# Two tiles of 64 bytes in an allocation: where an MLP's weights lie beside its one-hot rows

## The chip, the cores and the metric

The kernel runs on the 8 NeuronCores of one Trainium2 chip, each with its own share of the batch and the same program. The metric is the device time of the slowest core in microseconds (us). Each core has TensorE (matmuls, its weight loads shown as a row of their own, PEld), VectorE (DVE), ScalarE (ACT), GpSimd (POOL), SyncE (SP) and 16 DMA engines.

## The reference

A batch of 4096 rows of 48 category numbers goes through a multi-layer perceptron with batch norm in inference form:

```python
oh = one_hot(z, 48).reshape(4096, 48 * 48)          # 4096 x 2304
x = relu(bn(oh @ w1.T + b1))                        # 512 features
x = relu(bn(x @ w2.T + b2))                         # 256 features
for i in range(2):
    h = relu(bn(x @ rw1[i].T + rb1[i]))
    h = bn(h @ rw2[i].T + rb2[i])
    x = relu(h + x)
return (x @ wout.T + bout).reshape(-1)
```

All values are float32.

## The kernel before, in words

Each core takes 512 rows of the batch. Features lie on the 128 partitions, the 512 batch rows along the free dimension, so a matmul takes a block of weights as the stationary operand and activations as the moving rows, 512 (or 256, 128) columns at a time.

Layer one has 2304 inputs, which are 18 chunks of 128. For each chunk VectorE builds the one-hot rows (`make_onehot`, L406) by comparing a spread copy of the category numbers with a category per partition; they are float32r, 512 columns, and go round 9 slots of the tile `onehot`. The chunk's weights arrive by DMA in `w1_raw` and are split in two float32r parts: ScalarE writes the rounded part to `w1_hi` (L348, L352) and VectorE the remainder to `w1_lo` (L414). TensorE multiplies the one-hot rows by both, in four blocks of 128 output features: 18 x 2 x 4 = 144 matmuls (`fc1_product`, L213), summed in four PSUM banks. The last three chunks are taken block by block, so that the four sums end one after the other. Nine DMAs of 1, 1, 1, 1, 2, 3, 3, 3 and 3 chunks bring the weights, in the order of the SyncE queue, behind the category numbers (`z_rows`); the dense weights follow them.

The dense layers (w2 and four 256 x 256 layers, L261, L273) run in plain float32 with weights of the tile `dense_w` and moving rows of `h1`, `x0` to `x2`, `hid0`, `hid1`, each layer in two halves of the batch, the last in a half and two quarters. The trace shows each of their matmuls as two passes, each with its weight load. The output layer (L280) is one column of weights. Before layer one TensorE runs six bfloat16 matmuls on constants (L286), three that spread the category numbers (L290), and two fillers (L218).

The tiles in SBUF are allocated in the order of the lines L89 to L116. A tile starts where the last one ends, rounded up to 32 bytes per partition; the first of the kernel's own starts at byte 16,512 of a partition. From the shapes follow the starts: 

| tile | start before | modulo 128 | start after | modulo 128 |
|---|---|---|---|---|
| w1_raw | 16,512 | 0 | 16,576 | 64 |
| w1_hi | 53,376 | 0 | 53,440 | 64 |
| w1_lo | 90,240 | 0 | 90,304 | 64 |
| dense_w | 127,104 | 0 | 127,168 | 64 |
| bn_scale | 139,840 | 64 | 139,904 | 0 |
| z_rows | 140,224 | 64 | 140,288 | 0 |
| z_exact | 142,272 | 64 | 142,336 | 0 |
| pick | 144,832 | 64 | 144,896 | 0 |
| onehot | 145,600 | 64 | 145,728 | 64 |
| h1 | 164,032 | 64 | 164,160 | 64 |
| x0, x1, x2, hid0, hid1, presum0, presum1 | from 172,224 | 64 | from 172,352 | 64 |

Every block of weights that a matmul reads starts at a multiple of 512 bytes from its tile's start, every slot of rows at a multiple of 2,048, half and quarter slices at 1,024 and 512, so the residue of the tile is that of each of its operands.

Of the kernel before, what the change touches and what calls it, by code (L numbers as in the profile page):

```python
# [12 lines left out]
P = 128  # L13
# [12 lines left out]
CHUNKS = GROUPS * CGROUPS  # L26
M1, M2 = HD1 // P, HD2 // P
SLOTS = 9

TAIL_START = CHUNKS - 3  # L30

# [45 lines left out]
def mlp_kernel(nc, z_t, w1_t, dense_t, bn_vectors, wout_t, bout, y):  # L77
    with ExitStack() as ctx:
        def sb(name, shape, dt=F32):
            return ctx.enter_context(nc.sbuf_tensor(name, shape, dt))  # L80
# [5 lines left out]
            return ctx.enter_context(nc.semaphore(name))  # L86


        w1_raw = sb("w1_raw", [P, CHUNKS, HD1])  # L89
        w1_hi = sb("w1_hi", [P, CHUNKS, HD1], F32R)  # L90
        w1_lo = sb("w1_lo", [P, CHUNKS, HD1], F32R)
# [16 lines left out]

        pick_index = sb("pick_index", [P, GROUPS, CG, NG], I32)
        pick = sb("pick", [P, GROUPS, CG, NG], BF16)  # L110
        onehot = sb("onehot", [P, SLOTS, TB], F32R)
        h1 = sb("h1", [P, M1, TB])
        x = [sb(f"x{i}", [P, M2, TB]) for i in range(BLOCKS + 1)]
# [96 lines left out]
        def _(pe):  # L210
            def fc1_product(m, k, w, first, last):
                cols = slice(m * P, (m + 1) * P)
                return nc.tensor.matmul(fc1_ps[m][:, :], w[:, k, cols], onehot[:, k % SLOTS, :],  # L213
                                        start=first, stop=last)
# [183 lines left out]
        def _(dve):  # L398
            def make_onehot(k):
                g, cg = divmod(k, CGROUPS)  # L400
                if cg == 0:
                    dve.wait_ge(z_spread, g + 1)
                if k >= SLOTS:

                    dve.wait_ge(onehot_used, k - SLOTS + 1)
                nc.vector.tensor_scalar(onehot[:, k % SLOTS, :], z_ps[g][:, :],  # L406
                                        cats[:, cg:cg + 1], None,
# [129 lines left out]
```

## Time and profile before

| | us |
|---|---|
| median of 3 runs | 64.73 (64.72 to 65.1) |
| the profiled execution | 65.28 |
| its span on the slowest core, core 3 | 63.5 |
| spans of the eight cores | 61.9 to 63.5 |
| TensorE busy on core 3 | 60.7 (96%) |
| VectorE busy | 31.4 (49%) |
| ScalarE busy | 26.2 (41%) |

The time of the profiled execution is its own: the span of the slowest core and what lies around it, and it is not the median of the other runs. Busy times are unions of intervals that overlap, so that a busy TensorE can still be slower or faster; the pace of its matmuls is read from the starts of successive ones.

### The profile page before, as it was taken

The numbers are of one execution on the slowest core, as the hardware profiler recorded it, in microseconds if no ns is written. First come the engines' busy times: TensorE is split into PE (matmuls) and PEld (weight loads), VectorE is DVE, ScalarE is ACT, GpSimd is POOL, SyncE is SP. The second block draws the span as 40 slices with busy tenths as digits, with TensorE's granted clock in tenths as the row PEclk, the third lists the DMA queues.
The fourth block names the chain that finished last, engine by engine and source line by source line (L and its number), as shares of the span: only waits on it lengthen the run. The fifth ranks groups of instructions, "written<-read, shape, count | busy, mean of one in ns | idle before, by whom it ended". The sixth has DMA issues, their size and how long they took to land.

```text
span 63.5 us, 763 instructions; the slowest of 8 cores (61.9 to 63.5 us)
## 1 busy us (share of the span) xinstructions
PE 60.7 (96%) x275; PEld 48.5 (76%) x275; DVE 31.4 (49%) x66; ACT 26.2 (41%) x51; POOL 1.3 (2%) x7
## 2 busy tenths in 40 slices
PE   5999999999999999999999999999999999999970
PEld 1237888888888888888888888888888888889940
DVE  3648399999999999997300000000000055003870
ACT  5340664497582700000000445414066635852970
POOL 6200000000000000000000000000000000000000
PEclk9999999999999999999999999999999999999999
DMA  0595999998999960000000000000000000000000
GB/s 0 178 151 161 341 334 341 333 306 294 310 360 352 317 276 0 0 0 10 0 0 0 0 0 0 0 0 0 0 0 0 10 0 0 0 0 0 0 0 1
DMA packets 1801, 6.47 MB, mean 102 GB/s; under 512 B 468, under 2 KB 470, under 8 KB 1670
## 3 DMA queue, kind: packets, MB, share of 16 engines
q1 hardware_dynamic: 1796, 6.43, 32.8%
q8 instruction: 2, 0.03, 0.2%
q14 instruction: 1, 0.01, 0.0%
q10 hardware_dynamic: 2, 0.00, 0.0%
HBM read 6.43 MB, written 0.00 MB: 101 GB/s over the span
## 4 chain that ended last, share of the span: by engine, by line
PE 96%; DVE 1%; issue 0%
PE fc_ps L213 54%; PE fc_ps L261 14%; PE even_ps L261 11%; PE odd_ps L261 5%; PE odd_ps L286 4%; PE odd_ps L273 1%; PE fc_ps L273 1%; PE even_ps L290 1%; PE fc_ps L280 1%; PE odd_ps L218 1%; PE odd_ps L290 1%; DVE y_row L488 1%; PE even_ps L280 1%
## 5 line engine op out<-in xcount | busy, mean ns | idle before, releaser
L213 PE MATMUL fc_ps<-onehot,w_hi 128*128 128x512 f32 x72 | 22.3, 406 | 0.0
L213 PE MATMUL fc_ps<-onehot,w_lo 128*128 128x512 f32 x72 | 22.1, 404 | 0.0
L213 PEld LDWEIGHTS fc_ps<-onehot,w_hi 128*128 128x128 f32 x72 | 13.9, 195 | 3.3
L213 PEld LDWEIGHTS fc_ps<-onehot,w_lo 128*128 128x128 f32 x72 | 13.9, 193 | 3.3
L474 DVE SCALAR_TENSOR_TENSOR presum<-even_ps,bn_scale,x 128x256 f32<-128x256 f32 x4 | 1.8, 484 | 24.8 <-PE even_ps L261 24.8
L414 DVE TENSOR_TENSOR w_lo<-w_raw,w_hi 128x512 fp32r<-128x512 f32 (+1 forms) x21 | 12.4, 602 | 1.3 <-ACT w_hi L348 1.3
L352 ACT ACTIVATE w_hi<-w_raw 128x512 fp32r<-128x512 f32 x15 | 8.5, 622 | 5.0 <-DMA w_raw<-w_t 5.0
L406 DVE TENSOR_SCALAR onehot<-even_ps,cats 128x512 fp32r<-128x512 f32 x12 | 8.9, 741 | 0.8 <-PE even_ps L290 0.8
L338 ACT ACTIVATE h<-fc_ps,bn_shift,bn_scale 128x512 f32<-128x512 f32 x4 | 3.1, 778 | 8.6 <-PE fc_ps L213 8.6
L383 ACT ACTIVATE x<-presum,bn_shift 128x256 f32<-128x256 f32 (+1 forms) x9 | 3.9, 471 | 3.3 <-DVE presum L474 3.2
L406 DVE TENSOR_SCALAR onehot<-odd_ps,cats 128x512 fp32r<-128x512 f32 x6 | 4.4, 740 | 0.0
L348 ACT ACTIVATE w_hi<-w_raw 128x256 fp32r<-128x256 f32 x6 | 2.2, 409 | 4.0 <-DMA w_raw<-w_t 3.9
L261 PE MATMUL odd_ps<-x,dense_w 128*128 128x256 f32 x16 | 3.8, 379 | 0.0
L261 PE MATMUL fc_ps<-x,dense_w 128*128 128x256 f32 x16 | 3.8, 379 | 0.0
L261 PE MATMUL even_ps<-hid,dense_w 128*128 128x256 f32 x16 | 3.8, 379 | 0.0
L261 PE MATMUL fc_ps<-h,dense_w 128*128 128x256 f32 x16 | 3.6, 379 | 0.0
L261 PE MATMUL even_ps<-h,dense_w 128*128 128x256 f32 x16 | 3.6, 379 | 0.0
L286 PE MATMUL odd_ps<-const-bfloat16-1.0 128*128 128x512 bf16 x6 | 2.7, 623 | 0.8 <-PEq L530 0.8
L261 PEld LDWEIGHTS even_ps<-h,dense_w 128*128 128x128 f32 x16 | 3.0, 190 | 0.5
L261 PEld LDWEIGHTS odd_ps<-x,dense_w 128*128 128x128 f32 x16 | 3.0, 190 | 0.4
L261 PEld LDWEIGHTS fc_ps<-h,dense_w 128*128 128x128 f32 x16 | 3.0, 190 | 0.4
L261 PEld LDWEIGHTS fc_ps<-x,dense_w 128*128 128x128 f32 x16 | 3.0, 190 | 0.4
(52 smaller groups left out, 33.8 us busy)
## 6 DMA issues: line engine op xcount, KB each, us to landing
w_raw<-w_t SPq DMA_DIRECT2D x4, 768.0 KB, 11.5
dense_w<-dense_t SPq DMA_DIRECT2D x1, 1536.0 KB, 16.3
w_raw<-w_t SPq DMA_DIRECT2D x4, 256.0 KB, 5.4
w_raw<-w_t SPq DMA_DIRECT2D x1, 512.0 KB, 7.4
z_rows<-z_t SPq DMA_DIRECT2D x1, 96.0 KB, 2.0
vectors<-bn_vectors SPq DMA_DIRECT2D x1, 35.0 KB, 14.3
wout<-wout_t SPq DMA_DIRECT2D x1, 1.0 KB, 13.8
bout_sb<-bout SPq DMA_DIRECT2D x1, 0.0 KB
```

The source lines that it names most:

```text
L213: return nc.tensor.matmul(fc1_ps[m][:, :], w[:, k, cols], onehot[:, k % SLOTS, :], start=first, stop=last)
L261: last = nc.tensor.matmul(out_ps[m][:, cols], dense_w[:, w_chunk + k, m * P:(m + 1) * P], src[:, k, cols], start=(k == 0), stop=(k == k_ch ...
L273: last = nc.tensor.matmul(out_ps[m][:, cols], dense_w[:, w_chunk + k, m * P:(m + 1) * P], src[:, k, cols], start=(k == 0), stop=(k == k_ch ...
L280: return nc.tensor.matmul(y_out[q], wout[:, m:m + 1], x[BLOCKS][:, m, quarters[q]], start=(m == 0), stop=(m == M2 - 1))
L286: nc.tensor.matmul(odd_ps[1][:, :], one_w, one_rows, start=True, stop=True)
L338: return nc.scalar.activation(out, sums, ACT.Relu, bias=bn_shift[:, col:col + 1], scale=bn_scale[:, col:col + 1])
L348: nc.scalar.activation(w1_hi[:, k, cols], w1_raw[:, k, cols], ACT.Copy).then_inc(w1_hi_ready, 1)
L352: nc.scalar.activation(w1_hi[:, k, :], w1_raw[:, k, :], ACT.Copy).then_inc(w1_hi_ready, 1)
L383: nc.scalar.activation(x[i + 1][:, m, cols], presum[i][:, m, cols], ACT.Relu, bias=bn_shift[:, col:col + 1]).then_inc(x_ready[i + 1], 1)
L406: nc.vector.tensor_scalar(onehot[:, k % SLOTS, :], z_ps[g][:, :], cats[:, cg:cg + 1], None, ALU.is_equal).then_inc(onehot_ready, 1)
L414: nc.vector.tensor_tensor(w1_lo[:, k, cols], w1_raw[:, k, cols], w1_hi[:, k, cols].bitcast(F32), ALU.subtract).then_inc(w1_lo_ready, 1)
L474: nc.vector.scalar_tensor_tensor(presum[i][:, m, cols], sums[m][:, cols], bn_scale[:, col:col + 1], x[i][:, m, cols], ALU.mult, ALU.add).t ...
```

## The change

Two float32 tiles of 16 columns on 128 partitions, 64 bytes per partition each, are allocated and never used: `shift` ahead of `w1_raw` and `second_shift` ahead of `onehot`. All tiles from `w1_raw` to `pick` move by 64 bytes, `onehot` and all behind it by 128. No instruction, wait or transfer is added or taken away.

```diff
@@ -27,6 +27,9 @@
 M1, M2 = HD1 // P, HD2 // P
 SLOTS = 9
 
+
+SHIFT = 16
+
 TAIL_START = CHUNKS - 3
@@ -86,6 +89,7 @@
+        shift = sb("shift", [P, SHIFT])
         w1_raw = sb("w1_raw", [P, CHUNKS, HD1])
         w1_hi = sb("w1_hi", [P, CHUNKS, HD1], F32R)
         w1_lo = sb("w1_lo", [P, CHUNKS, HD1], F32R)
@@ -108,6 +112,7 @@
         pick_index = sb("pick_index", [P, GROUPS, CG, NG], I32)
         pick = sb("pick", [P, GROUPS, CG, NG], BF16)
+        second_shift = sb("second_shift", [P, SHIFT])
         onehot = sb("onehot", [P, SLOTS, TB], F32R)
         h1 = sb("h1", [P, M1, TB])
```

## Rows read from the trace of the kernel before

**Rows 1.** Table of cores: span and mean granted TensorE clock.

```profile
core 0: 61.9 us, clock 1.000
...
core 3: 63.5 us, clock 1.000
...
core 5: 63.2 us, clock 1.000
```

**Rows 2.** Chain that ended last, core 3: engines' shares; start, us, what.

```profile
PE 96%; DVE 1%; issue 0%
...
5.21 34.36 PE fc_ps L213 x144
39.58 3.45 PE even_ps L261 x16
```

**Rows 3.** TensorE in order of time, core 3, layer one: start, us, work.

```profile
13.28 1.10 PE L213 MATMUL fc_ps<-onehot,w_hi 128*128 128x512 f32 x4
14.21 1.10 PE L213 MATMUL fc_ps<-onehot,w_lo 128*128 128x512 f32 x4
...
23.54 1.10 PE L213 MATMUL fc_ps<-onehot,w_lo 128*128 128x512 f32 x4
...
33.81 0.40 PE L213 MATMUL fc_ps<-onehot,w_hi 128*128 128x512 f32 x1
...
39.18 0.40 PE L213 MATMUL fc_ps<-onehot,w_lo 128*128 128x512 f32 x1
```

**Rows 4.** The same view of core 3, the first dense passes.

```profile
39.41 3.62 PE L261 MATMUL even_ps<-h,dense_w 128*128 128x256 f32 x16
42.87 3.40 PE L261 MATMUL fc_ps<-h,dense_w 128*128 128x256 f32 x15
```

**Rows 5.** The same view of core 0, layer one.

```profile
12.17 1.08 PE L213 MATMUL fc_ps<-onehot,w_hi 128*128 128x512 f32 x4
...
37.58 0.39 PE L213 MATMUL fc_ps<-onehot,w_lo 128*128 128x512 f32 x1
```

**Rows 6.** The same view of core 3, start of layer one.

```profile
5.87 1.04 PE L213 MATMUL fc_ps<-onehot,w_lo 128*128 128x512 f32 x2
...
6.72 0.65 PE L213 MATMUL fc_ps<-onehot,w_hi 128*128 128x512 f32 x2
```

**Rows 7.** Stretches of core 3: busy us by engine, granted clock, DMA share, GB/s.

```profile
14.00:24.00 10.00, 10.00 (x44) 8.11 (x43) 10.00 (x17) 5.17 (x10) 0.00 (x0) 1.00 0.92 312
30.00:38.00 8.00, 8.00 (x36) 6.46 (x35) 0.63 (x4) 1.56 (x2) 0.00 (x0) 1.00 0.00 0
40.00:58.00 18.00, 18.00 (x86) 15.83 (x85) 1.83 (x4) 8.38 (x17) 0.00 (x0) 1.00 0.00 1
```

**Rows 8.** Groups by form, core 3: busy us, mean ns of one, idle before.

```profile
L213 PEld LDWEIGHTS fc_ps<-onehot,w_hi 128*128 128x128 f32 x72 | 13.9, 195 | 3.3
...
L261 PE MATMUL odd_ps<-x,dense_w 128*128 128x256 f32 x16 | 3.8, 379 | 0.0
...
L261 PEld LDWEIGHTS fc_ps<-h,dense_w 128*128 128x128 f32 x16 | 3.0, 190 | 0.4
...
L261 PE MATMUL fc_ps<-hid,dense_w 128*128 128x256 f32 x8 | 1.9, 379 | 0.0
```

**Rows 9.** VectorE in order of time, core 3.

```profile
16.37 0.68 DVE L414 TENSOR_TENSOR w_lo<-w_raw,w_hi 128x512 fp32r<-128x512 f32 x1
...
18.89 0.68 DVE L414 TENSOR_TENSOR w_lo<-w_raw,w_hi 128x512 fp32r<-128x512 f32 x1
...
27.71 0.68 DVE L414 TENSOR_TENSOR w_lo<-w_raw,w_hi 128x512 fp32r<-128x512 f32 x1
```

**Rows 10.** Core 5's chain and TensorE's wait; a DMA issue on core 3.

```profile
6.01 33.23 PE fc_ps L213 x144
...
PE fc_ps L213 <- ACT w_hi L348: 0.7, 1, 0.7
...
z_rows<-z_t SPq DMA_DIRECT2D x1, 96.0 KB, 2.0
```

## The prediction

> **What bounds the kernel now.** I read the table of cores first, for the core that sets the time: core 3 ends at 63.5 us, core 5 at 63.2, core 0 at 61.9 [rows 1]. The profiled execution took 65.28 us, so 1.78 us lie around the span; the median of the three runs, 64.73, is 0.55 lower. Then the chain of waits on core 3: 96% of it is TensorE, with 144 matmuls of layer one in 34.36 us and the dense passes behind them without a break [rows 2]. Nothing but TensorE's own pace, and the moment at which layer one starts, can move the end.
>
> So the third view is TensorE in order of time, read for the spacing of starts and not for the durations, which overlap. From 13.28 to 39.18 us there are 111 spacings on core 3 (22 rows of four matmuls and 24 of one, less one), 25.90 / 111 = 0.2333 us each [rows 3]. On core 0, same program, 25.41 / 111 = 0.2289 us [rows 5]. The reader is to compare that with two other spacings. The dense passes, with a weight load of the same length each (190 ns beside 195), stand 3.46 / 16 = 0.216 us apart [rows 4, 8]. The granted clock is 1.00 in all these stretches [rows 7], and 512 columns at that level, 2.4 GHz, are 0.2133 us by division. The early matmuls, 0.425 us apart [rows 6], are at what 512 columns take at the 1.2 GHz level, 0.427 us, with nothing on top. So layer one at the higher level carries 13 to 17 ns per matmul that the dense passes and the slow start do not carry. A dense pass covers 256 columns in the time in which layer one covers 512; the extra appears only where TensorE takes in the moving rows fastest. That is the one place that I find in the trace where an address could matter, and it is worth 139 x (0.2333 - 0.216) = 2.4 us on core 3 (139 spacings from the fifth matmul at 6.72 us to the last [rows 3, 6]).
>
> **What the change moves.** It adds no instruction, wait or transfer; every term is a change of an address. The kernel's own tiles lie one behind the other. The three copies of layer one's weights and the dense weights go from 0 to 64 (mod 128). The one-hot rows go from 64 to 64: they move by 128 bytes, as do all tiles behind them. The residues of the small tiles between (the batch-norm columns, the indices, the pick matrix) move by 64 too. So what differs to TensorE is that weights and rows, in layer one and in the dense layers alike, lay on opposite sides of a multiple of 128 before and lie on the same side after.
>
> Layer one's matmuls. The trace has no matmul of this kind at another residue, so the cost is bounded by the nearest rows. Below: the extra vanishes, 139 x 17.3 ns = -2.4 us on core 3. Core 5, with 33.23 us for 144 matmuls, could give back 33.23 - 144 x 0.216 = 2.1 us [rows 10], and both would end near 61.1 us of span. Above: the extra doubles, +2.4 us. I take zero, for two reasons from rows. First, core 3 holds its 0.2333 us from 14.21 to 23.54 us (40 spacings, 9.33 us) while VectorE is busy all the time and the DMA engines 92% of it, and holds it from 33.81 to 39.18 us (23 spacings, 5.37 us), in which no DMA runs and VectorE is nearly idle [rows 3, 7]. Those neighbours read and write other addresses in the same memory, and TensorE's spacing doesn't see them; so the extra looks like something inside TensorE's own sequence of load and matmul. Second, two cores run the same addresses at two spacings, so what sets the extra is in part the phase in which the sequence settled, not the address alone. And even if reads of weights and rows met in parts of the memory that alternate every 64 bytes, one matmul's rows span 2,048 bytes and a weight load 512 in about the same time: rows would pass the weights' side many times in either arrangement, and a shift of 64 would change the first meeting and little else. That is worked out, not seen.
>
> The Trainium skill's page "TensorE: Matmul & The Clock Gate" (Part 2: What happens when you issue a matmul, step 1) says that weight loads and moving rows have read ports of their own, so that a load takes no read bandwidth from the matmul beside it; its section "Back-to-back issue gap" makes 512 columns 215.8 ns. Measured here are 233 and 229, so in layer one the trace doesn't bear out the sum of these two; if the port rule alone holds, the extra isn't a read conflict, and the change is worth nothing. The page "SBUF — State Buffer" (Specifications (TRN2)) gives lines of 16 bytes; 64 is a multiple, so each row would start on a line as before, and that too gives zero.
>
> A change of phase alone is small. If all cores settled at 0.2289, core 3 would end 139 x 4.4 ns = 0.6 us earlier, at 62.9, and core 5 at 63.2 would be the last: -0.3 us. If all settled at 0.2333, core 5 would end near 63.8: +0.3 us. Both are within 1% (0.65 us), about what a measurement of this kernel can tell from no change.
>
> Dense passes. They stand at 0.216 us, near the floor; I cost them at nothing. Bound above: if a pass got the extra that layer one's matmuls have, 88 passes of 256 columns (five groups of 16, one of 8 [rows 8]) x 17.3 ns = +1.5 us.
>
> The other readers and writers of the moved tiles. VectorE needs 2.52 us for two chunks (16.37 to 18.89 us), TensorE 16 x 0.2333 = 3.73; the last split starts at 27.71 and is used at 33.81 us [rows 3, 9]. Either splitting engine could lose tens of per cent before TensorE waited; cost nothing, and if that cover were gone, each us would count in full. The first weight load is uncovered: on core 5 layer one waited 0.7 us for it [rows 10]. A later landing costs one to one at the start. The nearest row for a destination 64 off is the z rows' tile, which lies there now: 96 KB landed in 2.0 us [rows 10]; nothing marks it as slow. I take zero, with 0.3 us on either side.
>
> Sum: 65.28 + 0 for the profiled execution, 64.73 + 0 for the median: 64.7 us.
>
> **The rivals.** (1) The extra goes. For it: it is a fixed, locked amount that two cores show in different sizes, so it is an interaction in time, and the change alters the one relation between the two streams that an address can alter. Against: the spacing's indifference to other traffic. Worked out above as 2.3 to 2.4 us at most, as core 5 becomes the last: 62.4 us; half of it gives 63.5.
> (2) Rows and weights on the same side collide. Place: every matmul, in the dense layers too, whose 0.216 us were got with the two on opposite sides; it decides from the first matmul at the higher level. For it: the dense passes at the floor are consistent with opposite sides being the good arrangement. Against: layer one has the same arrangement now and isn't at the floor. Price: 1.5 us if the dense passes take on layer one's extra, 2.4 if layer one's extra doubles; I take 1.5: 66.2 us.
> (3) The change doesn't do what it says for one of the two: the one-hot rows keep their residue. That is certain from the sizes and is in the forecast; the effect of the weights' residue by itself is all that can show.
>
> **How the numbers follow.** No change over 1%: 0.53, with its own range 64.2 to 65.3 (the two phases, +-0.3, and the start of layer one, +-0.3). Faster, by all or part of the extra: 0.23, from 62.4 to 64.1. Slower: 0.24, of which about half lies below 66.2. The range 62.4 to 66.2 holds the first two and half of the third, some 88%; cutting at the next bound inward, 63.5, would leave out more than 2 in 10 together with the top.
>
> **What would show it.** Right: in the changed kernel the spacing of layer one on each core is 0.229 or 0.233 us, the dense passes 0.216, and first starts scatter as now. Rival 1: layer one between 0.216 and 0.225 us, with or without other engines busy. Rival 2: dense passes above 0.22, or layer one above 0.238. The supply term is wrong if TensorE idles before a layer-one matmul behind the split engines by more than the 0.7 us of core 5. The prediction fails most easily in the reason from other engines' traffic: TensorE may simply be served first, and then its two streams can still meet.

## The result and the profile after

Sixteen runs of each kernel: before 64.84 us median, after 65.28 us; the ratio after to before is 1.0061, with a 95% interval of 1.0037 to 1.0085. The medians are of all sixteen; the ratio leaves out the slow executions, such as one of 66.79 us before. The change makes the kernel slower, by less than 1% and by more than the measurement is uncertain. The profiled execution of the changed kernel took 65.57 us, its span on the slowest core is 63.8 us. Lines of the kernel are numbered up to 5 higher, so that layer one's matmul is L218 and the dense one L266.

The table of cores of the changed kernel, for the cores read below; it answers to [rows 1]:

```profile
core 0: 63.8 us, clock 1.000
core 1: 62.6 us, clock 1.000
...
core 7: 63.4 us, clock 1.000
```

TensorE in order of time on its core 1 (start, us, work), layer one and the first dense passes; it answers to [rows 3, 4]:

```profile
13.37 1.10 PE L218 MATMUL fc_ps<-onehot,w_lo 128*128 128x512 f32 x4
...
38.25 0.39 PE L218 MATMUL fc_ps<-onehot,w_lo 128*128 128x512 f32 x1
38.48 3.62 PE L266 MATMUL even_ps<-h,dense_w 128*128 128x256 f32 x16
41.93 3.62 PE L266 MATMUL fc_ps<-h,dense_w 128*128 128x256 f32 x16
```

From 13.37 to 38.25 us there are 107 spacings (the row at 13.37 begins with the 37th of 144 matmuls): 24.88 / 107 = 0.2325 us, against 0.2289 on core 0 before [rows 5]. Six of the eight cores show that spacing; before, six showed 0.2289. Cores 0 and 6 of the changed kernel stand at 0.2333, a spacing at which cores 3 and 7 stood before. These are the rows of core 0:

```profile
12.66 1.09 PE L218 MATMUL fc_ps<-onehot,w_lo 128*128 128x512 f32 x4
...
39.49 0.40 PE L218 MATMUL fc_ps<-onehot,w_lo 128*128 128x512 f32 x1
```

Between them lie 115 spacings, 26.83 / 115 = 0.2333 us. The dense passes are where they were: 3.45 / 16 = 0.216 us. So the time went into one place, 3.5 ns in each of some 139 matmuls, 0.49 us on a core that goes from the one spacing to the other.

Core 0, at the longer of the two spacings, ended last for a second reason, a wait. The wait, and a cut from its chain of waits:

```profile
PE fc_ps L218 <- ACT w_hi L353: 0.5, 1, 0.5
```

```profile
1.62 5.71 DMA w_raw<-w_t
...
7.92 31.97 PE fc_ps L218 x136
```

The second chunk of weights landed late and TensorE waited 0.5 us for its split, as core 5 had waited 0.7 for the first chunk before [rows 10]. Such waits are in both kernels. Experiments e1 and e3 below move the weights' landing place, and their ratios show no loss, so the change's 0.6% doesn't come from there.

The granted clock and the neighbours, core 0 after, in two stretches (columns as in [rows 7]):

```profile
14.00:24.00 10.00, 10.00 (x44) 8.03 (x44) 10.00 (x17) 5.60 (x11) 0.00 (x0) 1.00 0.92 312
30.00:38.00 8.00, 8.00 (x36) 6.45 (x35) 1.03 (x6) 1.56 (x2) 0.00 (x0) 1.00 0.00 0
```

The clock is 1.00 in both, and core 0's spacing is 0.233 us in both: it is the same beside busy neighbours as alone, as before.

### The profile page after: what moved, and what is told of

Same layout as the page of the kernel before. It is cut to its first block, busy times and chain, and to the rows that moved or that the text cites. A ratio compares the mean times of both kernels' runs of the same rounds, so it can differ in the third digit from the quotient of the medians.

```text
span 63.8 us, 763 instructions; the slowest of 8 cores (62.5 to 63.8 us)
## 1 busy us (share of the span) xinstructions
PE 60.6 (95%) x275; PEld 47.8 (75%) x275; DVE 31.4 (49%) x66; ACT 26.1 (41%) x51; POOL 1.3 (2%) x7
## 4 chain that ended last, share of the span: by engine, by line
PE 85%; DMA 9%; SPq 1%; ACT 1%; issue 1%; DVE 1%
PE fc_ps L218 50%; PE fc_ps L266 14%; PE even_ps L266 11%; DMA w_raw<-w_t 9%; PE odd_ps L266 5%; PE odd_ps L278 1%; PE fc_ps L278 1%; PE fc_ps L285 1%; ACT w_hi L353 1%; SPq L185 1%; SPq L189 1%; DVE y_row L493 1%; PE even_ps L285 1%
## 5 line engine op out<-in xcount | busy, mean ns | idle before, releaser
L218 PE MATMUL fc_ps<-onehot,w_hi 128*128 128x512 f32 x72 | 22.1, 403 | 0.5 <-ACT w_hi L353 0.5
L218 PE MATMUL fc_ps<-onehot,w_lo 128*128 128x512 f32 x72 | 21.7, 395 | 0.0
L218 PEld LDWEIGHTS fc_ps<-onehot,w_hi 128*128 128x128 f32 x72 | 13.6, 191 | 4.0 <-issue 0.9
L218 PEld LDWEIGHTS fc_ps<-onehot,w_lo 128*128 128x128 f32 x72 | 13.6, 190 | 3.5 <-DVE w_lo L419 0.2
L266 PE MATMUL fc_ps<-x,dense_w 128*128 128x256 f32 x16 | 3.8, 379 | 0.0
L266 PE MATMUL odd_ps<-x,dense_w 128*128 128x256 f32 x16 | 3.8, 379 | 0.0
L266 PE MATMUL even_ps<-hid,dense_w 128*128 128x256 f32 x16 | 3.8, 379 | 0.0
L266 PE MATMUL fc_ps<-h,dense_w 128*128 128x256 f32 x16 | 3.6, 379 | 0.0
L266 PE MATMUL even_ps<-h,dense_w 128*128 128x256 f32 x16 | 3.6, 379 | 0.0
L266 PEld LDWEIGHTS even_ps<-h,dense_w 128*128 128x128 f32 x16 | 3.0, 190 | 0.5
L266 PEld LDWEIGHTS fc_ps<-h,dense_w 128*128 128x128 f32 x16 | 3.0, 190 | 0.4
L266 PEld LDWEIGHTS fc_ps<-x,dense_w 128*128 128x128 f32 x16 | 3.0, 190 | 0.4
L266 PEld LDWEIGHTS odd_ps<-x,dense_w 128*128 128x128 f32 x16 | 3.0, 190 | 0.4
```

Of the source, the lines that this page charges most:

```text
L266: last = nc.tensor.matmul(out_ps[m][:, cols], dense_w[:, w_chunk + k, m * P:(m + 1) * P], src[:, k, cols], start=(k == 0), stop=(k == k_ch ...
```

## The experiments

Distance below is the one-hot rows' start minus the weights' start, written modulo 128 bytes as the tables of starts are: 64 before, 0 after. That is a way of writing and not a period that was measured: modulo 512, the step from one block of weights to the next, the distance is 64 before and 128 after, and no run leaves the stretch from 64 to 176. A distance of 0 below is 128, one of 32 is 160. A spacing is worked out from rows of TensorE in order of time; in those of e1 to e4 20 groups of four, so 80 matmuls, lie between the two rows shown. Theory A: TensorE's two streams of reads, a weight load and the moving rows, get in each other's way, and the distance sets how much. Theory B: the weights' own residue counts. Theory C: only the start of layer one moved. Theory D came up later: the extra over 0.2158 us (the spacing without an extra, measured in e7) is paid at the hand-over between matmuls. Runs without a ratio are one execution each and are read by their spacing alone.

**e1, the tile ahead of the weights alone.** Distance 64, with both residues exchanged.

```diff
+        shift = sb("shift", [P, 16])
         w1_raw = sb("w1_raw", [P, CHUNKS, HD1])
```

> Only the tile ahead of the weights: weights at 64 (mod 128), one-hot rows at 0; they lie on opposite sides, as before. Theory A, the two streams meet and their distance counts: layer one spaced 0.2289 us on most cores as before, a ratio to before of 1.000. Theory B, the weights' own residue counts (64 is bad for a load): 0.2325 us on most cores, ratio 1.006 as with both tiles. Theory C, the start of layer one (weights landing later), not the spacing, makes the 0.4 us: spacing 0.2289, ratio about 1.006.

Measured: ratio 0.9998, interval 0.9964 to 1.0031. Core 0:

```profile
13.42 1.07 PE L214 MATMUL fc_ps<-onehot,w_lo 128*128 128x512 f32 x4
...
31.72 1.08 PE L214 MATMUL fc_ps<-onehot,w_lo 128*128 128x512 f32 x4
```

18.30 / 80 = 0.2288 us, and seven of eight cores have it (core 6 stands at 0.2333). By the spacing theory B falls, by the ratio theory C.

**e2, the tile ahead of the rows alone.** Distance 0.

```diff
+        second_shift = sb("second_shift", [P, 16])
         onehot = sb("onehot", [P, SLOTS, TB], F32R)
```

> Only the tile ahead of the one-hot rows: weights at 0, rows at 0, on the same side. Theory A: 0.2325 us on most cores, ratio 1.006. Theory B: 0.2289 us, ratio 1.000. Theory C: weights land where they did, so ratio 1.000.

Measured: ratio 1.0060, interval 1.0023 to 1.0097. Core 0:

```profile
13.07 1.08 PE L214 MATMUL fc_ps<-onehot,w_hi 128*128 128x512 f32 x4
...
31.66 1.10 PE L214 MATMUL fc_ps<-onehot,w_hi 128*128 128x512 f32 x4
```

18.59 / 80 = 0.2324 us with the weights where they were before; core 4 stands at 0.2333, and no core at 0.2289. One tile does what the two of the change do, since either way the distance becomes 0. In e1 and e2 the rows even lie at the same byte, 145,664, and only the weights differ, by 64 bytes; e1 and the change have the same weights' addresses, and only the rows differ. So neither operand's address decides by itself.

The size fits as well. The mean span of all cores, in the executions that the ratio uses, is 63.18 us in e2, against 62.73 for the kernel before on the same chip, 0.45 us more; the spacing alone gives 0.49.

**e3, everything moved by 128 bytes.**

```diff
+        shift = sb("shift", [P, 32])
         w1_raw = sb("w1_raw", [P, CHUNKS, HD1])
```

> One tile of 128 bytes ahead of the weights: every tile moves by 128, all residues modulo 128 and all distances as before. If 128 is the period that counts, theories A and B both say 0.2289 us on most cores and ratio 1.000; a longer period in the weights' or rows' own address would show as another spacing. Under a longer period with distance alone counting, still 0.2289.

Measured: ratio 0.9969, interval 0.9929 to 1.0008. Core 0:

```profile
12.82 1.07 PE L214 MATMUL fc_ps<-onehot,w_hi 128*128 128x512 f32 x4
...
31.13 1.08 PE L214 MATMUL fc_ps<-onehot,w_hi 128*128 128x512 f32 x4
```

18.31 / 80 = 0.2289 us. Moving both operands together costs nothing, by 64 bytes in e1 or by 128 here. As the distance itself stays, e3 doesn't show that it counts modulo 128.

**e4, distance 32.**

```diff
+        shift = sb("shift", [P, 8])
         w1_raw = sb("w1_raw", [P, CHUNKS, HD1])
...
+        second_shift = sb("second_shift", [P, 24])
         onehot = sb("onehot", [P, SLOTS, TB], F32R)
```

> 32 bytes ahead of the weights and 96 ahead of the rows: weights at 32, rows at 64 (mod 128). Theory A: a distance not seen yet, so a spacing other than 0.2289 and 0.2325, between 0.216 and 0.240. Theory B with a rule of whole 64 bytes: 0.2289 or 0.2325 us. Theory C: 0.2289 us.

Measured: ratio 1.0095, interval 1.0059 to 1.0130. Core 0:

```profile
12.71 1.10 PE L215 MATMUL fc_ps<-onehot,w_hi 128*128 128x512 f32 x4
...
31.46 1.09 PE L215 MATMUL fc_ps<-onehot,w_hi 128*128 128x512 f32 x4
```

18.75 / 80 = 0.2344 us, a third spacing, and all eight cores have it. (0.2344 - 0.2289) x 139 = 0.76 us, 1.2% of 65 us, against 0.95% measured; the cores' mean span is 0.69 us above that of before.

**e5, eight distances in steps of 16 bytes in one kernel.** One slot of one-hot rows per chunk, with gaps between slots.

```diff
-SLOTS = 9
+SLOTS = 18
+PADS = [0, 0, 0, 4, 4, 8, 8, 12, 12, 16, 16, 20, 20, 24, 24, 28, 28, 28]
...
-        onehot = sb("onehot", [P, SLOTS, TB], F32R)
+        onehot = sb("onehot", [P, SLOTS * TB + PADS[-1]], F32R)
...
-                return nc.tensor.matmul(fc1_ps[m][:, :], w[:, k, cols], onehot[:, k % SLOTS, :],
+                return nc.tensor.matmul(fc1_ps[m][:, :], w[:, k, cols], onehot[:, k * TB + PADS[k]:(k + 1) * TB + PADS[k]],
...
-                nc.vector.tensor_scalar(onehot[:, k % SLOTS, :], z_ps[g][:, :],
+                nc.vector.tensor_scalar(onehot[:, k * TB + PADS[k]:(k + 1) * TB + PADS[k]], z_ps[g][:, :],
```

> Eighteen slots of one-hot rows instead of nine, one per chunk, with gaps of 16 bytes after every second chunk from the third on, so that rows minus weights (mod 128) goes through 64 (chunks 0 to 2), 80, 96, 112, 0, 16, 32 (two chunks each) and 48 (the last three). Theory A: the spacing changes at each gap; 0.2289 at 64, 0.2325 at 0, 0.2343 at 32 as measured, unknown between 0.216 and 0.240 at the rest, alike on all cores. If only whole 32 or 64 bytes count, pairs of residues show the same spacing.

TensorE on core 0, the row at which each distance begins; the first row shown lies within distance 64, the last is layer one's last matmul:

```profile
6.93 0.62 PE L214 MATMUL fc_ps<-onehot,w_lo 128*128 128x512 f32 x2
...
11.05 1.09 PE L214 MATMUL fc_ps<-onehot,w_hi 128*128 128x512 f32 x4
...
14.75 1.10 PE L214 MATMUL fc_ps<-onehot,w_hi 128*128 128x512 f32 x4
...
18.49 1.08 PE L214 MATMUL fc_ps<-onehot,w_hi 128*128 128x512 f32 x4
...
22.18 1.10 PE L214 MATMUL fc_ps<-onehot,w_hi 128*128 128x512 f32 x4
...
25.91 1.09 PE L214 MATMUL fc_ps<-onehot,w_hi 128*128 128x512 f32 x4
...
29.64 1.09 PE L214 MATMUL fc_ps<-onehot,w_hi 128*128 128x512 f32 x4
...
33.38 0.39 PE L214 MATMUL fc_ps<-onehot,w_hi 128*128 128x512 f32 x1
...
38.70 0.39 PE L214 MATMUL fc_ps<-onehot,w_lo 128*128 128x512 f32 x1
```

Between 6.93 and 11.05 lie 18 spacings, between the next six pairs 16 each, in the end 23:

| distance | 64 | 80 | 96 | 112 | 0 | 16 | 32 | 48 |
|---|---|---|---|---|---|---|---|---|
| us per matmul | 0.2289 | 0.2313 | 0.2338 | 0.2306 | 0.2331 | 0.2331 | 0.2338 | 0.2313 |

With rows given to 0.01 us a value of 16 spacings is good to some 0.6 ns, and the first matmuls behind a gap are still in transition. On every core 80, 112 and 48 stand at 0.2306 to 0.2313 and 0, 16, 32 and 96 at 0.2325 to 0.2338; among the last four the order changes from core to core. The distance of before, 64, is the best of the eight; none takes the extra away. Steps of 16 bytes count. That 0 isn't the worst, and that 32 and 96 cost as much or more, doesn't fit a picture in which only the same side or the opposite side counts. In the last three chunks, those of 48, the two parts of the weights alternate; in the other kernels with full loads the spacing there is within 0.6 ns of that of the chunks before.

**e6, loads of half the length.** Matmuls between the first and the last of a sum take 64 columns of weights, and so write 64 partitions of sums instead of 128.

```diff
                 cols = slice(m * P, (m + 1) * P)
-                return nc.tensor.matmul(fc1_ps[m][:, :], w[:, k, cols], onehot[:, k % SLOTS, :],
+                n = P if first or last else P // 2
+                cols = slice(m * P, m * P + n)
+                return nc.tensor.matmul(fc1_ps[m][:n, :], w[:, k, cols], onehot[:, k % SLOTS, :],
```

> Layer one's matmuls between the first and the last of each sum load 64 columns of weights instead of 128 and so leave out half of the output features' sums; rows are as before, 512 columns. Theory A, each weight load meets the rows as it reads: half as much to read, the extra over 0.2158 us about halves, spacing 0.222 to 0.225 us. Theory D, the extra is paid once per hand-over from one matmul to the next, whatever the load reads: spacing stays 0.229 to 0.233 us.

Core 2:

```profile
13.39 1.08 PE L215 MATMUL fc_ps<-onehot,w_lo 128*64 128x512 f32 x4
...
31.66 1.08 PE L215 MATMUL fc_ps<-onehot,w_lo 128*64 128x512 f32 x4
```

18.27 / 80 = 0.2284 us. The extra hardly fell, from 13.1 to 12.6 ns over 0.2158, where theory A asked for half. Theory A as put, that the extra as a whole is the reads that meet, falls here.

**e7, layer one in bfloat16.** `w1_hi`, `w1_lo` and `onehot` as BF16 tiles.

```diff
-        w1_hi = sb("w1_hi", [P, CHUNKS, HD1], F32R)
-        w1_lo = sb("w1_lo", [P, CHUNKS, HD1], F32R)
+        w1_hi = sb("w1_hi", [P, CHUNKS, HD1], BF16)
+        w1_lo = sb("w1_lo", [P, CHUNKS, HD1], BF16)
...
-        onehot = sb("onehot", [P, SLOTS, TB], F32R)
+        onehot = sb("onehot", [P, SLOTS, TB], BF16)
...
-                                        w1_hi[:, k, cols].bitcast(F32),
+                                        w1_hi[:, k, cols],
```

> One-hot rows and both parts of layer one's weights as bfloat16 (the rows are exact, the weights keep some 16 bits instead of nearly all): the same 144 matmuls of 512 columns, with half the bytes in both streams. Theory A: the streams have room, spacing 0.216 us as in the dense passes, 139 x 13 to 17 ns = 1.8 to 2.4 us less, ratio 0.963 to 0.972. Theory D: 0.229 to 0.233 us, ratio 1.00.

Measured: ratio 0.9662, interval 0.9577 to 0.9746. Core 2:

```profile
13.65 1.03 PE L213 MATMUL fc_ps<-onehot,w_lo 128*128 128x512 bf16 x4
...
30.91 1.03 PE L213 MATMUL fc_ps<-onehot,w_lo 128*128 128x512 bf16 x4
```

17.26 / 80 = 0.2158 us: no extra at all. The formula for an isolated gap in the Trainium skill's page "TensorE: Matmul & The Clock Gate" (Back-to-back issue gap) comes to 215.8 ns for 512 columns. Bfloat16 agrees with it to the last digit; float32r at full rate, 0.229 to 0.234 us here, does not. This version beats both kernels, at the price of weights kept to some 16 bits.

**e8, half loads at distance 0.** The edits of e6 and e2 together.

> As the kernel with loads of 64 columns (half of the output features' sums left out), with a tile of 64 bytes ahead of the rows, so weights at 0 and rows at 0. If the address counts where a load begins: about 0.232 us, as with full loads. If it counts in the later part of a load, or by the number of reads that meet: 0.228 us, as with half loads and rows at 64.

Core 2:

```profile
13.19 1.08 PE L216 MATMUL fc_ps<-onehot,w_hi 128*64 128x512 f32 x4
...
31.54 1.08 PE L216 MATMUL fc_ps<-onehot,w_hi 128*64 128x512 f32 x4
```

18.35 / 80 = 0.2294 us, 1.0 ns above half loads at distance 64, where full loads have 3.5. On cores 0 and 6 it is 2.7 ns, and in the last 24 matmuls, where the two parts of the weights alternate, some 2.8 on most cores. So the distance still acts with half loads, by less than with full ones; neither answer is met cleanly.

**e9 and e10, loads of 32 columns and of one, distance 64.** As e6 with `n` 32 and 1.

> Loads of 32 columns (three quarters of the output features' sums left out), addresses as before. Theory D, paid once per hand-over whatever the load reads: 0.228 to 0.229 us. Theory A in the part that is left of it, a meeting within the first columns: less, 0.218 to 0.226 us.

> Loads of one column (nearly all of the output features' sums left out), addresses as before. Theory D: 0.228 us still. Theory A: hardly anything is read beside the rows, 0.216 us. A spacing near 0.2158 with 0.228 at 32 columns would put the meeting into the first columns of a load.

Loads of 32 columns on core 2, then loads of one column:

```profile
12.62 1.09 PE L215 MATMUL fc_ps<-onehot,w_hi 128*32 128x512 f32 x4
...
31.15 1.09 PE L215 MATMUL fc_ps<-onehot,w_hi 128*32 128x512 f32 x4
```

```profile
12.64 1.09 PE L215 MATMUL fc_ps<-onehot,w_hi 128*1 128x512 f32 x4
...
31.17 1.09 PE L215 MATMUL fc_ps<-onehot,w_hi 128*1 128x512 f32 x4
```

Both 18.53 / 80 = 0.2316 us, above full loads at the same distance; the other cores stand there or at 0.2311. Neither theory has that: the extra doesn't need long loads, and a full load at distance 64 even goes with a smaller one.

**e11, bfloat16 with both tiles of the change.**

> The bfloat16 form of layer one (weights kept to some 16 bits) with both tiles of the change, weights and rows at 64. If the address acts only through the extra, which bfloat16 doesn't have: 0.2158 us as without the tiles, ratio to before about 0.966 again. If the residue has a price of its own: 3 to 4 ns more per matmul, ratio 0.972.

Measured: ratio 0.9673, interval 0.9633 to 0.9713. Core 2:

```profile
13.70 1.03 PE L215 MATMUL fc_ps<-onehot,w_lo 128*128 128x512 bf16 x4
...
30.96 1.03 PE L215 MATMUL fc_ps<-onehot,w_lo 128*128 128x512 bf16 x4
```

17.26 / 80 = 0.2158 us. Where there is no extra, the tiles cost nothing.

**e12, two matmuls of 256 columns for one of 512.** Loads of 32 columns, distance 64.

```diff
                 cols = slice(m * P, (m + 1) * P)
-                return nc.tensor.matmul(fc1_ps[m][:, :], w[:, k, cols], onehot[:, k % SLOTS, :],
-                                        start=first, stop=last)
+                n = P if first or last else P // 4
+                cols = slice(m * P, m * P + n)
+                for h in ([slice(0, TB)] if first or last else [slice(0, half), slice(half, TB)]):
+                    ins = nc.tensor.matmul(fc1_ps[m][:n, h], w[:, k, cols], onehot[:, k % SLOTS, h],
+                                           start=first, stop=last)
+                return ins
```

> Each layer-one matmul between the first and the last of a sum is cut in two of 256 columns, with loads of 32 columns (three quarters of the output features' sums left out). If the extra is paid per hand-over, a pair takes 2 x (0.1067 + 0.0025 + 0.013 to 0.016) = 0.244 to 0.250 us. If it is paid per column of float32r rows, a pair takes 2 x 0.1092 + 0.013 to 0.016 = 0.231 to 0.234 us.

Core 0, groups of eight:

```profile
13.09 1.07 PE L216 MATMUL fc_ps<-onehot,w_hi 128*32 128x256 f32 x8
...
30.32 1.07 PE L216 MATMUL fc_ps<-onehot,w_lo 128*32 128x256 f32 x8
```

19 groups lie between, so 76 pairs: 17.23 / 76 = 0.2267 us a pair. Twice as many hand-overs cost no more, rather less than one matmul of 512 with the same load (0.2316). Theory D, 0.244 to 0.250, falls. Payment per column, 0.231 to 0.234, is met on cores 1 and 5 alone, which show 0.233 us a pair; that the other six are below it stays unexplained.

**e13, loads of one column at distance 0.** The edits of e10 and e2 together.

> Loads of one column (nearly all of the output features' sums left out), weights at 0 and rows at 0. If the distance acts through what a load reads beside the rows: no difference to loads of one column with rows at 64, 0.231 to 0.232 us. If it acts at the start of a load alone: another spacing, by 2 ns or more.

Core 2:

```profile
13.09 1.09 PE L216 MATMUL fc_ps<-onehot,w_hi 128*1 128x512 f32 x4
...
31.58 1.09 PE L216 MATMUL fc_ps<-onehot,w_hi 128*1 128x512 f32 x4
```

18.49 / 80 = 0.2311 us, against 0.2316 at distance 64, and the two kernels' other cores lie at either of these; in the last 24 matmuls distance 0 is some 0.6 ns longer on the cores' average. Where a load reads next to nothing, the distance makes hardly a difference.

**e14, one column of rows 512 times.**

```diff
-                return nc.tensor.matmul(fc1_ps[m][:, :], w[:, k, cols], onehot[:, k % SLOTS, :],
+                return nc.tensor.matmul(fc1_ps[m][:, :], w[:, k, cols],
+                                        onehot[:, k % SLOTS, 0:1].broadcast_to([P, TB]),
```

> Every layer-one matmul takes the first column of its one-hot rows 512 times (step 0), so all batch rows get the first one's sums; loads are full, addresses as before. If the extra comes from walking through the memory at full rate: 0.2158 us. If it comes from the float32r format or the hand-over: 0.229 to 0.233 us still.

Core 3:

```profile
13.20 1.03 PE L213 MATMUL fc_ps<-onehot,w_hi 128*128 128x512 f32 x4
...
30.67 1.03 PE L213 MATMUL fc_ps<-onehot,w_hi 128*128 128x512 f32 x4
```

17.47 / 80 = 0.2184 us. Same format, same loads, same hand-overs: of 13.1 ns of extra 2.6 are left when TensorE doesn't walk through the memory, so the forecast of 0.2158 us is met but for these. Most of the extra comes with taking float32r rows from successive addresses at full rate.

What the fourteen runs leave is a statement in two parts. Shown: the change's loss is the distance between rows and weights (e1 to e5); most of the extra needs successive float32r addresses at full rate (e7, e14), it is there with loads of one column (e9, e10) and isn't paid per hand-over (e12); the longer the loads, the more the distance counts, by 3.5 ns between 64 and 0 with full loads, 1.0 to 2.8 with half loads, at most 0.6 with one column (e2, e8, e13). Not shown: what in the memory or in TensorE the two streams share; whether it is the loads' reads or the number of partitions written that makes long loads differ, as both shrink together in e6 to e13; over which period the distance counts; and why a full load at distance 64 gives a shorter spacing than a load of one column.

## Why the prediction was wrong, point by point

- **What bounds the kernel.** Held. TensorE's pace is the end, layer one's extra was the one place where an address could matter, and that is where the 0.4 us are.
- **What the change moves.** Held in that the relation of weights and rows is all that counts; e1 and e3 move the same tiles without a loss. The picture of two sides didn't hold: distance 32, halfway between, is slower than the same side (0.2344 us in e4 against 0.2324 in e2).
- **Layer one's matmuls, "I take zero".** This step failed. The term is 3.5 ns x 139 = 0.49 us per core, inside the bounds of -2.4 and +2.4, and the choice of zero between them was wrong. On the slowest of eight cores it shows as 0.44 us between the medians, 0.40 by the ratio; that it is less there because some cores stood at 0.2333 before, too, is an argument and not measured.
- **Its first reason**, that the spacing doesn't see other engines' traffic, was a true reading and a wrong conclusion. It is as true after. That the neighbours don't disturb TensorE says nothing on its own two streams; the last sentence of the prediction named that hole, and the weight should have gone there.
- **Its second reason**, two cores at two spacings with the same addresses, was read too widely. What was seen is a short list for each distance, 0.2289 or 0.2333 at distance 64, 0.2325 or 0.2333 at 0, and 0.2344 alone at 32. The address sets the list; that the phase at the start chooses from it is argued, not shown. The sign set for being right, 0.229 or 0.233 us on each core, was too coarse for this: it takes 0.2325 for 0.233.
- **Its third reason**, that rows pass the weights' side many times in either arrangement, was an argument from a picture of the memory that no row showed. e2, e8 and e13 tell against it: a shift that changed the first meeting alone would be worth as much to a short load as to a long one, and it is worth more the longer the load.
- **The two rules that it drew on.** The Trainium skill's page "TensorE: Matmul & The Clock Gate" (Part 2, step 1) says that loads take no read bandwidth from the matmul beside them. Between e1 and e2 the rows' addresses are the same and those of the loads alone make 3.5 ns, which speaks against that for float32r rows; the measurement decides. The Trainium skill's page "SBUF — State Buffer" (Specifications (TRN2)) gives lines of 16 bytes. That each row still starts on a line was no ground for zero, as distances 16 bytes apart differ by 2 to 3 ns in e5 (64 to 80, 80 to 96, 96 to 112).
- **Dense passes at nothing.** Held, 0.216 us in all kernels; their rows come at half the pace.
- **Other readers and writers.** Held: e1, where the weights land 64 bytes off, has a ratio of 0.9998, and the longest wait shown after is 0.5 us, where 0.7 was seen before.
- **The rivals.** Rival 2 had the sign, and that rows and weights disturb each other by where they lie, with the wrong place (dense passes) and three times the size. Rival 1 took the opposite relation; none of the eight distances of e5 gives it.
- **The chances.** The time is within 1%, in the likeliest case's own range of 64.2 to 65.3, and that is luck: the case was made of phases and starts, and the 0.6% come from neither. Its sum for all cores at 0.2333, +0.3 us, comes near the number for another reason. It had the cores settle anew among the spacings that they had; in the profiled executions at distance 0 (e2 and the change) no core is left at 0.2289, while at distance 64 (before, e1, e3) six or seven of eight are there.

## What to carry to other kernels

Where matmuls follow each other without a gap, read the spacing of their starts against columns over clock, per core; an extra there is worth more attention than any duration, and if it changes from core to core, ask what sets its values before calling it chance. In this kernel float32r rows at full rate cost 6% over bfloat16, and where tiles lie (rows minus weights) moves that by up to 2.5 points, so that a tile put between them can shift a time by 0.6 to 1%, while one ahead of both (e1, e3) does nothing; before a small difference is put down to an edit's work, compare the addresses, or pad so that the distance stays. One kernel whose slots lie at different distances measures several in a single run.

## What the runs showed of the hardware that was not expected

The distance between weights and float32r rows acts in steps of 16 bytes and is best at 64 of the eight values tried (0.2289 us against 0.2306 to 0.2344); the addresses themselves, moved together by 64 or 128 bytes, don't count. At distance 64, loads of 32 columns or one go with a longer spacing, 0.2316 us, than loads of 128 (0.2289) or 64 (0.2284). Two matmuls of 256 float32r columns with loads of 32 take 0.2267 us on six of eight cores, where one of 512 takes 0.2316. Bfloat16 rows stand at 0.2158 us at either distance, and three tiles of another type were worth 3.4%, more than five times what the change of addresses costs.
